# Four adapter ids packed into one integer by GpSimd and unpacked in SyncE's registers, with a new order of transfers in SyncE's list

## The chip, the cores and the metric

One core of one Trainium2 chip. The metric is the time of one execution on the device, in microseconds. The kernel is written by hand for five engines, each with a list of its own: TensorE (PE), VectorE (DVE), ScalarE (ACT), GpSimd (POOL) and SyncE (SP), which computes nothing and issues most of the transfers. The lists meet only in semaphores.

## The reference

The input x is (64, 32, 512) float32; each of the 64 batch entries has ids of its own: a session, a length, a channel count and an adapter (6 to 15). Per entry, cut to what matters:

```python
W = W_sess[session_ids]                       # first stage: small per-session layer
h = gelu(einsum('bct,bch->bht', xm, W) + b)
c = (einsum('bht,hs->bst', h, W2) + b2) * tmask
x = x + c.astype(f16) @ dequantize(qweight, qzeros, scales) + bias
# second stage: base layer and the adapter of the entry
A, Bw = lora_A_w[adapter_ids], lora_B_w[adapter_ids]
r = x @ base_weight.T + base_bias + einsum('bsr,bor->bso', einsum('bsd,brd->bsr', x, A), Bw)
H, z = r @ W.T + b, r @ A_ffn
# routing over 8 experts (softmax, top 2, maxima over the whole batch), weights p_mix
x = x + H + (z * p_mix) @ Bmat * 0.5
```

## The kernel before

The 2048 rows of x are 16 tiles of 128 rows, so a tile holds four batch entries (`BT` = 4) with up to four adapters. All of x lies in SBUF in `x_all`. The weights are multiplied together at the start: `G` is the product of the base layer and W with the identity added, `L` the product of the adapters' B side with W (`L_dram`, 512 rows, written to memory and gathered back per tile by GpSimd), and `AT` the transposed A side of all 32 adapters, split in a high and a low part. Per tile then:

- `hidden(t)`, `cond(t)`, `ffn(t)` on TensorE make the first stage, with ScalarE and VectorE between them. `hidden(t)` reads x in its plain layout: tiles 4 to 7 come by the load x2, 8 to 11 by x3, 12 to 15 by x4, and it needs the masked session weights `wsel`, which GpSimd gathers (`gather_w`) and masks (`mask_w`).
- `x_transpose(t)` on VectorE turns x for the addition. It reads a second copy of x in another layout, loaded four tiles at a time by `load_by_range(u)` (four transfers of 256 KB, u = 0 to 3, for tiles 4u to 4u + 3), into slots of `x_all` that are free at that time.
- `h_and_z(t)` on TensorE multiplies the new x with the A side of the tile's four adapters and with the part of G that the routing needs. The four adapters are brought side by side into `az_buf[t % 6]` by `fetch_az(t)`: four transfers of 64 KB each, SBUF to SBUF, from `AT` at an address that hangs on the adapter's id.
- `h_transpose`, `h_to_z` and `main(t)` finish the tile. `main(t)` is 14 products of 512 columns, its last two with the L rows from `gather_L(t)`.
- After the last tile the routing is worked out, and the results are added and stored (`FINISH`).

TensorE's list is written out by hand (lines 1307 to 1456): the products of the weights first, then `hidden(n + 1)` at the end of each iteration n, `h_and_z(n - 3)` in the midst of it. The first tile's `h_and_z(0)` stands behind `L(3)`, the last of the four blocks of L.

SyncE's list before (lines 243 to 331): loads of the weights, x0, x1, range 0 and x2; `store_L(0)`; then it waits for `s_Ap` at 4 and loads range 1; `store_L(1)`; it waits for `s_Alo` at 4 (AT is complete) and for the ids (`dma["lora"]`); `fetch_az(0)` to `fetch_az(5)`; x3; `fetch_az(6)` to `(9)`; range 2 once `s_lo` is 5 (five tiles are split by `x_lo`); `fetch_az(10)`, `(11)`; x4; `fetch_az(12)`; range 3 once `s_lo` is 9; the last three fetches; the stores of the results. `fetch_az(t)` from t = 6 on also waits until `h_and_z(t - 6)` has freed its buffer. In `fetch_az` the id is read from SBUF into a register with `value_load`, once for each of the four entries (line 295), and the transfer is issued with an address made from it (line 296).

GpSimd's list at the start: constants and masks, the load `bb_raw` (line 395), four loads of the bias (line 397), then behind `s_ids` the gathers `gather_w(0)` to `(3)`, `mask_w(0)`, the mask `hmask`, and `mask_w(1)` to `(3)`. `link` makes each operation wait for the one before it. The ids in `lora_i` come by the last of eight loads in ScalarE's queue (line 467). TensorE's `hidden(0)` waits for `mask_w(0)`.

Of the kernel before, what the change touches and what calls it, by code (L numbers as in the profile page):

```python
# [8 lines left out]
I32 = mybir.dt.int32  # L9
ALU = mybir.AluOpType  # L10
# [6 lines left out]
def adaln_ffn_program(nc, x, sess_ids, seq_lens, lora_ids, chan_counts, W_sess, b_sess, W2, b2,  # L17
# [7 lines left out]
    NT = NB * C // P  # L25
    BT = P // C
    NS, _, HID = W_sess.shape
    NA, RK, _ = lora_A.shape
    KC = D // P
# [19 lines left out]
    with ExitStack() as ctx:  # L49
        def sb(name, shape, dt):  # L50
            return ctx.enter_context(nc.sbuf_tensor(name, shape, dt))

        def sem(name):
            return ctx.enter_context(nc.semaphore(name))
# [27 lines left out]
        Rz = sb("Rz", [P, KC, ZW], F32)  # L82
        ident = sb("ident", [P, P], F32)
        lora_i = sb("lora_i", [1, NB], I32)
        m32 = sb("m32", [P, BT], F32)
        m16 = sb("m16", [P, 2, BT], F32)
        m4 = sb("m4", [P, 4, BT], F32)
# [67 lines left out]
        NAZ = len(az_buf)  # L155
# [31 lines left out]
        dma = {n: sem("dma_" + n) for n in names_dma}  # L187
# [5 lines left out]
            "ids_row", "ids_psum", "ids_ready", "dequant_done", "zero_nibbles", "zeros_f16", "fill_ready"))  # L193
        s_pool, s_chain = sem("pool_chain"), sem("dve_chain")
        s_len, s_bias, s_cc = sem("lengths_ready"), sem("bias_spread"), sem("c_biased")
        s_xtr = sem("x_transposed")
        s_xr = [sem(f"x_range_in{u}") for u in range(4)]
        s_Wtr, s_WThi, s_WTlo = sem("W_psum"), sem("WT_hi"), sem("WT_lo")
        s_Wbhi, s_Wblo, s_lBhi, s_lBlo = sem("Wb_hi"), sem("Wb_lo"), sem("lB_hi"), sem("lB_lo")
# [2 lines left out]
        s_Ap, s_Ahi, s_Alo = sem("A_psum"), sem("AT_hi"), sem("AT_lo")  # L202
# [40 lines left out]
        def _(sp):  # L243
            def load_x(name, a, b):
                sp.dma_start(x_all[:, a:b, :], x_rows[a * P:b * P, :].rearrange("(a p) t -> p a t", p=P)).then_inc(dma[name], 16)
# [9 lines left out]
            def load_by_range(u):  # L255
                for g in range(P // C):
                    sp.dma_start(x_all[C * g:C * (g + 1), RANGES[u]:RANGES[u] + 4, :].rearrange("c t (j n) -> c (t j) n", n=P),  # L257
                                 x[4 * BT * u:4 * BT * (u + 1), :, P * g:P * (g + 1)].rearrange("b c n -> c b n")).then_inc(s_xr[u], 16)
# [27 lines left out]
            def store_L(m):  # L286
                sp.wait_ge(s_Llo, m + 1)
                sp.dma_start(L_dram[m * P:(m + 1) * P, :].rearrange("p (s n) -> p s n", s=2),
                             L_st[:, m % 2, :, :].bitcast(F32)).then_inc(s_L_st[m], 16)

            def fetch_az(t):
                if t >= NAZ:
                    sp.wait_ge(s_hz, t - NAZ + 1)
                for j in range(BT):
                    a = sp.value_load(lora_i[:, BT * t + j:BT * t + j + 1], min_val=0, max_val=NA - 1)  # L295
                    sp.dma_start(az_buf[t % NAZ][:, j:j + 1].rearrange("p j k s r -> p j (k s r)").bitcast(F32),  # L296
                                 AT[:, bass.ds(a, 1)].rearrange("p a k s r -> p a (k s r)").bitcast(F32)).then_inc(s_az[t % NAZ], 16)

# [1 line left out]
            sp.dma_start(L_z_dram.rearrange("(m p) w -> p m w", p=P),  # L300
                         Lz_st.rearrange("p m s w -> p m (s w)").bitcast(F32)).then_inc(s_Lz_st, 16)
            store_L(0)
            sp.wait_ge(s_Ap, KC)
            load_by_range(1)
            store_L(1)
            sp.wait_ge(s_Alo, KC)
            sp.wait_ge(dma["lora"], 16)
            fetch_az(0)
            for t in range(1, NAZ):
                fetch_az(t)  # L310
            sp.wait_ge(s_xtr, 4)
            load_x("x3", 8, 12)
            for t in range(NAZ, NT):
                fetch_az(t)
                if t == 9:
                    sp.wait_ge(s_lo, 5)
                    load_by_range(2)
                if t == 11:
                    sp.wait_ge(s_xtr, 8)
                    load_x("x4", 12, 16)  # L320
                if t == 12:
                    sp.wait_ge(s_lo, 9)
                    load_by_range(3)

# [9 lines left out]
        def _(pool):  # L334
            count = [0]

            def link(ins):
                count[0] += 1
                ins.then_inc(s_pool, 1)
                pool.wait_ge(s_pool, count[0])  # L340
# [52 lines left out]
                    bass.IndirectOffsetOnAxis(idx_l[:, t:t + 1], 0)).then_inc(s_Lr[u], 16)  # L393

            pool.dma_start(bb_raw[:, :], bb.rearrange("(p j) -> p j", j=KC)).then_inc(dma["bb"], 16)
            for k in range(KC):
                pool.dma_start(bias_col[:, k:k + 1],
                               bias16_in.rearrange("(g k i a) -> k g i a", g=P // C, i=C, a=1)[k]).then_inc(dma["bias"], 16)
# [1081 lines left out]
```

## Time and profile before

| | us |
|---|---|
| median of 3 runs | 199.32 |
| lowest, highest | 198.28, 199.89 |
| the profiled execution | 198.78 |
| its span, first to last instruction | 197.0 |
| TensorE busy in it | 166.9 (85%) |
| VectorE, ScalarE, GpSimd busy | 133.1, 90.1, 74.5 |
| mean granted clock of TensorE | 0.939 |

The profile is of one execution; durations are taken from it and its span, and the difference of 1.8 us between span and time lies ahead of the first instruction and behind the last. A group in the timeline is a run of instructions of one line and form on one engine; the brackets behind it give the idle time of the engine ahead of it and what ended that. The source line 456 is a copy of ScalarE, 679 a two-input operation of VectorE, whatever their tiles. SyncE's register and issue instructions have no busy time on the page; the timeline of its queue and the chain of waits show them.

### The profile page before, as it was taken

To read this page: it belongs to the slowest core of one execution; us is meant where nothing else is said; L and a number is where in the kernel's file an instruction comes from. 1 tells how busy PE (TensorE), PEld (TensorE's weight loads), DVE (VectorE), ACT (ScalarE), POOL (GpSimd) and SP (SyncE) were. 2 spreads that over 40 slices of the span, in tenths; PEclk is the share of its full clock that TensorE was granted. 3 is DMA by queue.
4 is the path that set the end of the run, shared out by engine and by line. 5 is a ranking of instruction groups with operands and counts; after the bars stand their busy time and mean duration, and the time that the engine had idled before them with its cause. 6 is when DMAs were issued, how large, how long until landed. Compare 5 with 4: busy or idle time off the path is not lost.

```text
span 197.0 us, 4203 instructions
## 1 busy us (share of the span) xinstructions
PE 166.9 (85%) x1401; PEld 121.1 (61%) x1401; DVE 133.1 (68%) x324; ACT 90.1 (46%) x196; POOL 74.5 (38%) x101
## 2 busy tenths in 40 slices
PE   6969999999849697619940499999999999999993
PEld 2747644776527475507720277777778877878882
DVE  5999998867926879452700868988886465865651
ACT  0651876367716658404700547788753341006200
POOL 7986820034342538704330055641613261330000
PEclk9999999999997999966995579999999999999999
DMA  4998891999741515994269379762301247363994
GB/s 128 301 229 199 144 210 42 217 371 213 214 165 47 178 57 158 283 330 137 63 152 242 93 274 223 198 159 74 109 29 53 83 121 205 113 213 110 353 355 144
DMA packets 41726, 34.43 MB, mean 175 GB/s; under 512 B 15962, under 2 KB 33370, under 8 KB 41706
## 3 DMA queue, kind: packets, MB, share of 16 engines
q1 hardware_dynamic: 37280, 22.87, 43.8%
q0 software_dynamic: 3808, 11.09, 18.1%
q10 hardware_dynamic: 618, 0.22, 0.4%
q8 instruction: 11, 0.18, 0.4%
q14 instruction: 9, 0.07, 0.1%
HBM read 23.41 MB, written 6.55 MB: 152 GB/s over the span
## 4 chain that ended last, share of the span: by engine, by line
PE 55%; SPq 26%; issue 6%; DVE 5%; DMA 4%; ACT 1%; POOL 1%; DVEq 0%; POOLq 0%; ACTq 0%
PE ps_all L1298 21%; SPq L296 12%; SPq L295 10%; PE ps_all L1144 6%; PE ps_all L1252 4%; DMA x_all<-in_x 4%; SPq L257 4%; PE ps_all L1302 3%; PE ps_all L1224 3%; PE ps_all L1273 3%; PE ps_all L1236 2%; PE ps_all L1435 2%; PE ps_all L1271 2%; PE ps_all L1157 2%; DVE pid_f L698 2%
## 5 line engine op out<-in xcount | busy, mean ns | idle before, releaser
L1298 PE MATMUL ps_all<-G,xT_all 128*128 128x512 f32 x192 | 55.3, 423 | 0.0
L1298 PEld LDWEIGHTS ps_all<-G,xT_all 128*128 128x128 f32 x192 | 35.8, 198 | 11.6 <-issue 5.5
L370 POOL DMA_INDIRECT wsel<-in_L_cond_W_sess,idx_w x16 | 16.5, 1033 | 62.1 <-PE ps_all L1224 60.4
L532 ACT ACTIVATE gel<-ps_all,bsess 128x256 f32<-128x256 f32 x64 | 25.1, 476 | 12.1 <-PE ps_all L1224 11.3
L1224 PE MATMUL ps_all<-x_all,wsel 32*64 32x256 f32 x256 | 12.6, 450 | 15.9 <-ACT c L541 11.0
L382 POOL DMA_INDIRECT lz<-L_z_dram,idx_l x16 | 16.4, 1025 | 18.8 <-PE ps_all L1285 16.1
L391 POOL DMA_INDIRECT WT<-L_dram,idx_l x16 | 15.6, 973 | 13.7 <-PE ps_all L1302 10.1
L1252 PEld LDWEIGHTS ps_all<-cT,W 128*128 128x128 f16 x256 | 15.5, 99 | 6.7 <-issue 6.7
L679 DVE TENSOR_TENSOR xT_all<-ps_all,xT_all 64x128 fp32r<-64x128 f32 (+2 forms) x21 | 7.9, 376 | 16.4 <-ACT xT_all L456 16.1
L838 DVE STREAM_TRANSPOSE x_all<-x_all 128x512 f32<-128x512 f32 x16 | 11.2, 697 | 11.1 <-DMA x_all<-in_x 11.1
L1252 PE MATMUL ps_all<-cT,W 128*128 128x128 f16 x256 | 18.3, 225 | 0.0
L1224 PEld LDWEIGHTS ps_all<-x_all,wsel 32*64 32x64 f32 x256 | 4.2, 143 | 18.3 <-issue 17.6
L456 ACT ACTIVATE xT_all<-x_all 128x512 fp32r<-128x512 f32 x20 | 12.4, 634 | 5.7 <-DMA x_all<-in_L_cond_lora_B_w 4.8
L679 DVE TENSOR_TENSOR xT_all<-x_all,xT_all 128x512 fp32r<-128x512 f32 x20 | 13.6, 692 | 1.8 <-ACT xT_all L456 1.7
L456 ACT ACTIVATE xT_all<-ps_all 128x128 fp32r<-128x128 f32 (+1 forms) x20 | 6.8, 342 | 16.3 <-PE ps_all L1285 10.0
L456 ACT ACTIVATE x_all<-ps_all 128x512 f32<-128x512 f32 x11 | 6.3, 595 | 16.8 <-DVE x_all L838 11.0
L541 ACT ACTIVATE c<-ps_all,b2col 128x512 f16<-128x512 f32 x16 | 11.0, 688 | 4.7 <-PE ps_all L1236 4.6
L1144 PE MATMUL ps_all<-WT,Wbs 128*128 128x512 f32 x48 | 12.5, 405 | 0.3 <-DVE Wbs L679 0.3
L1302 PE MATMUL ps_all<-WT,xT_all 128*128 128x512 f32 x32 | 10.4, 407 | 2.1 <-DMA WT<-L_dram,idx_l 2.1
L456 ACT ACTIVATE f<-ps_all 128x512 f16<-128x512 f32 x16 | 9.6, 598 | 5.7 <-PE ps_all L1252 5.6
L1177 PE MATMUL ps_all<-WT,xT_all 128*128 128x512 f32 x48 | 12.0, 399 | 0.0
L376 POOL TENSOR_SCALAR wsel<-wsel,mch 128x64 f32<-128x64 f32 x16 | 10.7, 670 | 3.2 <-DMA wsel<-in_L_cond_W_sess,idx_w 2.6
(193 smaller groups left out, 298.9 us busy)
## 6 DMA issues: line engine op xcount, KB each, us to landing
x_all<-in_x SPq DMA_DIRECT2D x16, 256.0 KB, 5.6
out<-x_all SPq DMA_DIRECT2D x15, 256.0 KB, 2.7
x_all<-in_x SPq DMA_DIRECT2D x3, 1024.0 KB, 8.1
Wbs<-AT SPq DMA_DIRECT2D x40, 64.0 KB, 2.5
az<-AT SPq DMA_DIRECT2D x24, 64.0 KB
x_all<-in_L_ffn_W SPq DMA_DIRECT2D x2, 512.0 KB, 4.4
x_all<-in_L_cond_base_weight SPq DMA_DIRECT2D x4, 256.0 KB, 6.5
x_all<-in_L_cond_lora_B_w SPq DMA_DIRECT2D x4, 256.0 KB, 7.7
```

The source lines that it names most:

```text
L295: a = sp.value_load(lora_i[:, BT * t + j:BT * t + j + 1], min_val=0, max_val=NA - 1)
L296: sp.dma_start(az_buf[t % NAZ][:, j:j + 1].rearrange("p j k s r -> p j (k s r)").bitcast(F32), AT[:, bass.ds(a, 1)].rearrange("p a k s r - ...
L370: nc.gpsimd.indirect_dma_start(wsel[:, u, :], None, W_sess.rearrange("s c h -> (s c) h"), bass.IndirectOffsetOnAxis(idx_w[:, t:t + 1], 0)) ...
L382: nc.gpsimd.indirect_dma_start(lz[:, t % 2, :].bitcast(F32), None, L_z_dram, bass.IndirectOffsetOnAxis(idx_l[:, t:t + 1], 0)).then_inc(s_l ...
L456: return nc.scalar.activation(dst, src, ACT.Copy)
L532: nc.scalar.activation(gel[:, j, :], ps[j][:, 0:TH], ACT.Gelu, bias=bsess[:, BT * t + j:BT * t + j + 1]).then_inc(s_gelu, 1)
L679: return nc.vector.tensor_tensor(o, a, bb_, op)
L1144: last = mm(G_bank[k][:, :], Wbs[:, a, j, k * P:(k + 1) * P], WT[:, c, j, :], start=j == 0 and q == 0, stop=False, skip_group_check=True)
L1224: last = mm(ps[j][HID * q:HID * (q + 1), 0:TH].rearrange("h (m e) -> h m e", e=2), wsel[rows, t % NW, :], x_all[rows, t, :].rearrange("c ( ...
L1252: last = mm(ps_f[:, k * P:(k + 1) * P], W16[:, c, k * P:(k + 1) * P], cT, start=c == 0, stop=c == KC - 1)
L1298: mm(dst, xT_all[:, t, a * KC + j, :], G[:, c, j, :], start=i == 0, stop=False, skip_group_check=True)
L1302: last = mm(dst, xT_all[:, t, NX - 1, :], L_rows[:, t % NW, i - NP, :], start=False, stop=i == NP + 1, skip_group_check=True)
```

## The change

GpSimd makes one integer per tile out of its four adapter ids, id0 + 32 id1 + 1024 id2 + 32768 id3, for all 16 tiles at once in `lora_pk` (one partition, 16 elements, seven linked operations behind a wait for the ids). SyncE loads that integer once per tile, and gets each id with a shift and a mask in a register. It waits for `s_pk` in place of `dma["lora"]`. In SyncE's list range 1 goes behind `store_L(1)` and `fetch_az(0)`, x3 behind `fetch_az(2)` (before: `(5)`), range 2 behind `fetch_az(4)` (`(9)`), x4 behind `fetch_az(7)` (`(11)`), range 3 behind `fetch_az(9)` (`(12)`); their waits are the same, but for the one for `s_Ap`, which is left out: the wait for `s_Alo` at 4, now ahead of range 1, implies it.

```diff
+        lora_pk = sb("lora_pk", [1, NT], I32)
@@ SyncE
             def fetch_az(t):
                 if t >= NAZ:
                     sp.wait_ge(s_hz, t - NAZ + 1)
+                packed = sp.value_load(lora_pk[:, t:t + 1], min_val=0, max_val=NA ** BT - 1)
                 for j in range(BT):
-                    a = sp.value_load(lora_i[:, BT * t + j:BT * t + j + 1], min_val=0, max_val=NA - 1)
+                    a = (packed >> 5 * j) & (NA - 1)
                     sp.dma_start(...)
...
             store_L(0)
-            sp.wait_ge(s_Ap, KC)
-            load_by_range(1)
             store_L(1)
             sp.wait_ge(s_Alo, KC)
-            sp.wait_ge(dma["lora"], 16)
+            sp.wait_ge(s_pk, 1)
             fetch_az(0)
-            for t in range(1, NAZ):
+            load_by_range(1)
+            for t in range(1, NT):
                 fetch_az(t)
-            sp.wait_ge(s_xtr, 4)
-            load_x("x3", 8, 12)
-            for t in range(NAZ, NT):
-                fetch_az(t)
-                if t == 9:
+                if t == 2:
+                    sp.wait_ge(s_xtr, 4)
+                    load_x("x3", 8, 12)
+                if t == 4:
                     sp.wait_ge(s_lo, 5)
                     load_by_range(2)
-                if t == 11:
+                if t == 7:
                     sp.wait_ge(s_xtr, 8)
                     load_x("x4", 12, 16)
-                if t == 12:
+                if t == 9:
                     sp.wait_ge(s_lo, 9)
                     load_by_range(3)
@@ GpSimd, between bb_raw and the loads of the bias
+            pool.wait_ge(dma["lora"], 16)
+            ids4 = lora_i[:, :].rearrange("a (t j) -> a j t", j=BT)
+            link(nc.gpsimd.tensor_copy(lora_pk[:, :], ids4[:, BT - 1, :]))
+            for j in range(BT - 2, -1, -1):
+                link(nc.gpsimd.tensor_scalar(lora_pk[:, :], lora_pk[:, :], NA, None, ALU.mult))
+                last = nc.gpsimd.tensor_tensor(lora_pk[:, :], lora_pk[:, :], ids4[:, j, :], ALU.add)
+                if j > 0:
+                    link(last)
+            last.then_inc(s_pk, 1)
```

## Rows read from the trace of the kernel before

**Rows 1.** The page: span, and TensorE's busy tenths in 40 slices.

```profile
span 197.0 us, 4203 instructions
...
PE   6969999999849697619940499999999999999993
```

**Rows 2.** Timeline of TensorE: start, us, line, tiles, count, [idle before <-releaser].

```profile
18.99 0.70 PE L1224 MATMUL ps_all<-x_all,wsel 32*64 32x256 f32 x16
...
56.93 0.60 PE L1273 MATMUL ps_all<-az,xT_all 128*128 128x256 f32 x3 [3.37 <-issue]
...
68.69 0.60 PE L1273 MATMUL ps_all<-Wbs,xT_all 128*128 128x256 f32 x3 [1.86 <-DMA Wbs<-AT]
...
72.50 0.52 PE L1273 MATMUL ps_all<-Wbs,xT_all 128*128 128x256 f32 x3
...
79.71 0.73 PE L1302 MATMUL ps_all<-WT,xT_all 128*128 128x512 f32 x2 [2.07 <-DMA WT<-L_dram,idx_l]
...
87.78 1.16 PE L1224 MATMUL ps_all<-x_all,wsel 32*64 32x256 f32 x16 [4.79 <-DMA x_all<-in_x]
...
111.31 1.16 PE L1224 MATMUL ps_all<-x_all,wsel 32*64 32x256 f32 x16 [10.74 <-ACT c L541]
...
118.85 0.71 PE L1224 MATMUL ps_all<-x_all,wsel 32*64 32x256 f32 x16
...
124.19 0.71 PE L1224 MATMUL ps_all<-x_all,wsel 32*64 32x256 f32 x16
```

**Rows 3.** Timeline of SyncE's queue: start and duration of groups of issues.

```profile
40.10 6.14 SPq L257 DMA_DIRECT2D x_all<-in_x  x4
...
60.39 19.00 SPq L296 DMA_DIRECT2D Wbs<-AT  x16
79.44 0.59 SPq L245 DMA_DIRECT2D x_all<-in_x  x1
...
99.65 2.19 SPq L257 DMA_DIRECT2D x_all<-in_x  x4
```

**Rows 4.** Two stretches: engines' busy us (instructions), then PEclk, DMA share, GB/s.

```profile
57.00:62.00 5.00, 5.00 (x57) 3.26 (x58) 2.12 (x6) 1.58 (x4) 0.00 (x0) 0.66 0.24 67
87.80:92.50 4.70, 4.70 (x26) 3.23 (x27) 0.24 (x1) 2.12 (x6) 2.43 (x3) 0.52 0.60 193
```

**Rows 5.** The chain that ended last, in order of time: start, us, what.

```profile
53.38 0.49 SPq L296
...
101.35 7.63 DMA x_all<-in_x
```

**Rows 6.** Lines 296 and 295 by instruction: min/median/max ns, first and last start.

```profile
L296 SPq FUSED_REGOPS  x64: 51/51/51, 49.5 to 133.0; - x64
L296 SPq DMA_DIRECT2D Wbs<-AT x40: 494/494/1168, 60.4 to 133.1; - x40
...
L295 SPq TENSOR_LOAD <-lora_i x64: 262/268/857, 48.4 to 132.5; - x64
L295 SPq FUSED_REGOPS  x64: 152/152/192, 49.1 to 132.8; - x64
```

**Rows 7.** Timeline of VectorE: the low half of L's second block.

```profile
43.48 0.69 DVE L679 TENSOR_TENSOR xT_all<-ps_all,xT_all 128x512 fp32r<-128x512 f32 x1 [1.10 <-ACT xT_all L456]
```

**Rows 8.** Timeline of GpSimd in the first 22 us.

```profile
2.45 0.19 POOL L344 TENSOR_SCALAR_AFFINE_SELECT m<-m 128x8 f32<-128x8 f32 x1
...
7.83 2.79 POOL L397 DMA_DIRECT2D bias_col<-in_L_ffn_bias  x4
10.92 1.06 POOL L370 DMA_INDIRECT wsel<-in_L_cond_W_sess,idx_w  x1 [0.30 <-issue]
...
17.67 0.51 POOL L376 TENSOR_SCALAR wsel<-wsel,mch 128x64 f32<-128x64 f32 x1 [1.52 <-DMA wsel<-in_L_cond_W_sess,idx_w]
...
21.84 0.59 POOL L346 TENSOR_SCALAR_AFFINE_SELECT rowsel<-rowsel 128x4 f32<-128x4 f32 x1
```

**Rows 9.** Timeline of ScalarE's queue: the load of the adapter ids.

```profile
4.68 0.48 ACTq L467 DMA_DIRECT2D lora_i<-in_itok_B  x1
```

More of the change, by code:

```diff
@@ L195, in adaln_ffn_program @@
         s_len, s_bias, s_cc = sem("lengths_ready"), sem("bias_spread"), sem("c_biased")
-        s_xtr = sem("x_transposed")
+        s_xtr, s_pk = sem("x_transposed"), sem("ids_packed")
         s_xr = [sem(f"x_range_in{u}") for u in range(4)]
```

## The prediction

> **What bounds the kernel now.** I read the page first, its 40 slices of 4.9 us [rows 1]: TensorE is near 9 tenths from the fourth slice to the tenth and again from the 24th on, and the digits between jump from 9 to 0. The timeline of TensorE says what stands there, by the idle time ahead of a group [rows 2]. Between 53 and 112 us it stands still five times: 3.37 us before `h_and_z(0)` at 56.93, 1.86 before `h_and_z(2)` at 68.69, 2.07 before the L rows of `main(0)` at 79.71, 4.79 before `hidden(8)` at 87.78, and 10.74 before `hidden(9)` at 111.31. After that a tile takes 5.34 us (118.85 to 124.19) with TensorE busy all along. So the kernel has two regimes: from about 112 us the bound is TensorE, and between 53 and 112 it is something else.
>
> The chain of waits names it: from 40 to 101 us it runs through SyncE's queue, lines 257, 295 and 296 [rows 3, 5]. SyncE isn't slow in computing; it is slow in issuing. The load for range 2 goes out at 99.65 [rows 3] and its last DMA takes until 109.0 [rows 5]; the transpose of tile 8, and through ScalarE's and TensorE's order `hidden(9)`, wait for it. What it needed (`s_lo` at 5) was long there; it stood behind `fetch_az(0)` to `fetch_az(9)` in the list. The same goes for x3, issued at 79.44 behind `fetch_az(5)`, for which `hidden(8)` stands.
>
> The granted clock of two stretches shows a second price [rows 4]: behind the 3.37 us stop TensorE runs at 0.66 of full clock for 5 us, behind the 4.79 us stop at 0.52 for 4.7 us (near the lower level, 1.2 GHz). The first tile behind the 10.74 us stop takes 7.54 us (111.31 to 118.85) where the next takes 5.34 [rows 2].
>
> **SyncE's list, cheaper.** Today each of 64 adapter ids costs one load of a register from SBUF (268 ns), two register operations (152 and 51), an assert and the DMA issue (494) [rows 6]: 0.97 us without the assert. The four tiles from 60.39 took 19.00 us [rows 3], 4.75 a tile or 1.19 an id, so the assert and the gaps between the instructions are 0.22, some 40 ns at each. Of the 1.19 the address is 0.09 and the issue 0.53 with their gaps; load, first operation and assert are the other 0.57, and after the change a tile has them once; and four times an unpacking, the address and the issue. The trace shows no shift and mask in a register. Bounds: 51 ns with its gap (0.09) if it is one operation like the address, 2 x 0.19 if two like the 152 ns one; I take 0.14, nearest to the cheap row, since both are plain arithmetic on a register. So 0.57 + 4 x (0.14 + 0.09 + 0.53) = 3.6 us a tile, bounds 3.4 and 4.6. That is 1.15 us less per tile; where TensorE's 5.34 us a tile is the bound it is hidden and worth nothing, and it counts only in the first tiles.
>
> What a load costs decides little here: the trace has 268 ns [rows 6]. The Trainium skill, "DMA: Bandwidth & Descriptors", section "Latency and other measured facts", puts a floor of about 600 ns under a tensor load, which would make the saving 3 x 0.6 = 1.8 us a tile. The trace doesn't agree with it, and the sum keeps the measured load.
>
> **SyncE's list, reordered.** `store_L(1)` no longer stands behind the four loads of range 1, which take 6.14 us from 40.10 [rows 3]. It needs `s_Llo` 2, there at 44.17 [rows 7], so `fetch_az(0)` starts at about 44.7, its last issue begins at 47.8, not at 53.38, and ends at 48.3. Its data were used 3.55 us after that issue began (53.38 to 56.93) [rows 2, 5], so they are there at 51.3, ahead of the 53.56 (56.93 - 3.37) at which TensorE wants them: the 3.37 us stop goes. Then, without shifts at the start (next part): range 1 at 48.3 to 50.3, `fetch_az(1)` to 53.9, `fetch_az(2)` to 57.5, x3 at about 58.3 (it waits for the transpose of tile 3), `fetch_az(3)` to 62.4, `fetch_az(4)` to 66, range 2 at 68 to 70 (it waits for `x_lo(4)`; both waits are placed by VectorE's order, which moves with TensorE), `fetch_az(5)` to 74, `fetch_az(6)`, `fetch_az(7)`, x4 at 81. TensorE without its stops and its slow clock (priced below) wants az(2) at 68.69 - 3.37 - 1.86 - 1.7 = 61.8, az(3) 3.8 us on (as 68.69 to 72.50) at 65.6, x3 at 87.78 - 6.9 - 4.79 = 76.1, `hidden(9)` at 111.31 - 6.9 - 4.79 - 2.3 - 10.74 = 86.6 and so range 2 some 2.3 us ahead of that (109.0 to 111.31), at 84.3. x3 then has 17.8 us and range 2 has 16 where they took 8.3 (79.44 to 87.78) and 9.35. A shift of the start moves both sides alike. So the stops of 4.79 and 10.74 go, and that of 1.86. Removed: 3.37 + 1.86 + 4.79 + 10.74 = 20.8 us.
>
> With them the slow clock: 5.00 x 0.34 = 1.7, 4.70 x 0.48 = 2.3, and 7.54 - 5.34 = 2.2: 6.2 us. Together 27.0.
>
> The 2.07 us for the L rows stay: the gather stands on GpSimd behind a gather that waits for `hidden(6)`, so it moves with TensorE. It will now have range 2 beside it, and az(3) lands only about when it is wanted, behind x3 in the same queue. Below nothing excludes a free ride (0); above, each could cost 2 to 3 us. I take 1.3 for both.
>
> **The packing on GpSimd.** Seven linked operations on one partition and 16 elements, behind a wait for `dma["lora"]`, and ahead of the four bias loads (2.79 us) and of `gather_w(0)` [rows 8]. What is queued behind it: the four gathers of W_sess, `mask_w(0)`, the mask `hmask`. `hidden(0)` waits for `mask_w(0)`, which ended at 18.18; TensorE began `hidden(0)` at 18.99 [rows 2], so 0.8 us are covered, and past that every us stops TensorE, which is busy from there to 53 [rows 1] and passes it on to the end. When the ids land the trace doesn't show: issued at 4.68 [rows 9], earliest before GpSimd is free at 7.83 (no wait), latest by the 6.75 us which the gather for `mask_w(0)` took (10.92 to 17.67), 11.4. I take 4 us, 8.7. An operation: above, the small mask at 21.84, 0.59 us, 0.67 with a gap; below, the mask at 2.45, 0.19; I take 0.4, between them, since VectorE is busy beside it as it was at 21.84 and the elements are fewer. So 2.8 for seven (1.3 to 4.7). Then `gather_w(0)` starts at 8.7 + 2.8 + 2.8 + 0.3 = 14.6 instead of 10.92, and the mask ends at 14.6 + 6.75 + 0.51 = 21.9 if the gather takes as long as before, 20.6 if it meets a little less traffic. Shift: 1.6 to 2.9, I take 2.5. Bounds: 0 (no wait, short operations, a landing in 4 us: 18.6), and 7.4 (11.4 + 4.7 + 3.1 + 7.3 = 26.5).
>
> **The sum.** 197.0 - 27.0 + 1.3 + 2.5 = 173.8 us of span. The profiled execution took 198.78 for its 197.0, the median of the runs is 199.32, so 2.3 above the span: 176.1.
>
> **Rivals.** (a) The start costs more: the ids land late or GpSimd is slow on integers, the shift is 4 to 7.4 us, and a stop of such a length may also cost 2 us of clock, as those of 3.37 and 4.79 did: 178 to 183. For it speaks the 6.75 us of a gather of small rows at that time; against it that the ids are one row of 256 bytes. (b) Transfers now stand in a row: `fetch_az(1)`, `(3)` and `(5)` are issued right behind 1 MB each. If those land only when the megabyte has (8.3 us after issue for x3), az(3) comes at 58.3 + 8.3 + 1 = 67.6, 2 us late, az(1) and az(5) up to 1 to 2 us late each, the L rows 2 more; with a fall of the clock 6 to 8 us over the forecast's 1.3: 181 to 183. The Trainium skill has the rule for it ("DMA: Bandwidth & Descriptors", section "Queues, rings and completion order": descriptors are consumed in ring order on each DMA engine, though completion isn't ordered); by it az(3) lands behind x3, without it 3.55 us after its last issue. The trace leaves it open, as in it no short transfer is wanted soon behind a long one. (c) The unpacking costs as much as what it replaces (4.6 us a tile): reordering alone then brings the large stops down, but az(2) comes at about 64, az(3) and (4) after it 2 us late each: 180. (d) The other sign: mechanism (b) at all five places (az(1), (3), (5), (8), (10)). It decides from (201.3 - 176.1) / 5 = 5 us of stop at each; az(8) and (10) are issued over 10 us ahead of their use, and the megabytes of x3 and range 2 took 8.3 and 9.35, so I give it little.
>
> **Chances.** Forecast (172 to 178): 0.60. (a) 0.15, (b) 0.12, (c) 0.06, (d) 0.03; the rest, 0.04, for a better outcome than 172: with a shift of 0, no 1.3 and no stop for the L rows it is 199.3 - 27.0 - 2.07 = 170.2. The range from 171.5 to 184 takes in the forecast, (a), (b) and (c). Of the outcomes only (d) and a mishap of the kind in (b) that costs three times as much come near the old time: faster by over 1% 0.95, within 1% (what a measurement of this kernel can tell from no change) 0.02, slower 0.03.
>
> **What would show each step.** Of the changed kernel: 16 register loads, and about 3.6 us from one fetch to the next where nothing waits; no chain of SyncE's queue between 50 and 100 us; `h_and_z(0)` at 53.6 plus the shift with no idle time before it; `hidden(8)` and `hidden(9)` with none; `hidden(0)` at about 21.5, no longer 18.99, with a stop of about 2.5 us; a clock of 1.0 from 20 us on; the stop for the L rows still 2 to 4 us. The forecast is wrong if the start shifts by more than 4 us, if `h_and_z(1)` or `(3)` stand for a DMA for over 2 us, or if the tiles 5 to 9, which ran apart from each other before, take clearly more than 5.34 us once they are back to back.

## The result and the profile after

| | before | after |
|---|---|---|
| median of 3 runs, us | 199.32 | 186.72 |
| ratio, 95% interval | | 0.936 (0.926 to 0.946) |
| the profiled execution, its span | 198.78, 197.0 | 186.72, 185.0 |
| mean granted clock | 0.939 | 0.972 |

The change takes 6.4% off. The prediction had 176.1 us (171.5 to 184.0): the sign is right, the size is not; half of the gain it reckoned with isn't there. Now and then an execution of a kernel takes 1.5% or more longer than its shortest; the ratios leave such executions out, the medians don't. The changed kernel's page, its span and the 40 slices (4.6 us each) of TensorE, its clock and the DMA engines:

```profile
span 185.0 us, 4178 instructions
...
PE   6869169999999978889699996999999999999993
...
PEclk9999969999999999699999997999999999999999
DMA  3899990029957988399995596624304064673993
```

Against [rows 1] the zeros and fours in the middle are gone, but a 1 stands in the fifth slice, at 18 to 23 us, and in the middle the DMA engines are at 8 or 9 in slices 14 to 16 (60 to 74 us) and at 9 in slices 18 to 21 (79 to 97 us). The timeline of TensorE in the changed kernel, the groups that answer to [rows 2] and every other one with over 0.5 us of idle time ahead of it:

```profile
24.70 1.16 PE L1233 MATMUL ps_all<-x_all,wsel 32*64 32x256 f32 x16 [5.66 <-POOL wsel L376]
...
60.17 0.52 PE L1282 MATMUL ps_all<-az,xT_all 128*128 128x256 f32 x3
...
66.88 0.60 PE L1282 MATMUL ps_all<-az,xT_all 128*128 128x256 f32 x3 [1.19 <-DMA az<-AT]
...
73.84 0.33 PE L1288 MATMUL ps_all<-ident,hm 128*128 128x128 f32 x1 [0.76 <-DVE hm L688]
...
75.41 0.84 PE L1282 MATMUL ps_all<-Wbs,xT_all 128*128 128x256 f32 x3 [0.54 <-issue]
...
82.76 0.73 PE L1311 MATMUL ps_all<-WT,xT_all 128*128 128x512 f32 x2 [0.82 <-DMA WT<-L_dram,idx_l]
...
85.97 0.71 PE L1233 MATMUL ps_all<-x_all,wsel 32*64 32x256 f32 x16
...
89.56 0.38 PE L1294 MATMUL ps_all<-lz,xT_all 128*128 128x64 f32 x2 [1.40 <-DMA lz<-L_z_dram,idx_l]
...
98.30 0.71 PE L1233 MATMUL ps_all<-x_all,wsel 32*64 32x256 f32 x16
...
112.80 0.38 PE L1294 MATMUL ps_all<-lz,xT_all 128*128 128x64 f32 x2 [1.64 <-DMA lz<-L_z_dram,idx_l]
```

What is to be seen, in order of time. `hidden(0)` starts at 24.70, 5.7 us later than in [rows 2], behind a stop of 5.66 us that ends with GpSimd's mask. `h_and_z(0)` follows the work before it without a stop (60.17 for 56.93). Then come six small stops: 1.19 before `h_and_z(1)`, for az(1); 0.76 before `h_transpose(2)`, for a mask of VectorE; 0.54 before `h_and_z(3)`, for which the row names no cause; 0.82 for the L rows; and 1.40 and 1.64 before `h_to_z`, which waits for the small gather into `lz`. `h_and_z(2)`, for which [rows 2] have 1.86, has no stop. The stops of 4.79 and 10.74 us in [rows 2] have no successor: `hidden(8)` (85.97) and `hidden(10)` (98.30) follow at once. The group at 111.31 in [rows 2], which the prediction called `hidden(9)`, is `hidden(10)`; the numbers it took from the row hold, the name doesn't.

In a ledger, kernel before less kernel after: 3.2 us behind at `h_and_z(0)`'s start (60.17 to 56.93), 13.0 ahead at `hidden(10)` (111.31 to 98.30), 12.0 ahead at the end (197.0 to 185.0). Seven stretches of the changed kernel (busy us of PE, PEld, DVE, ACT and POOL with their instructions, then TensorE's granted clock, the DMA engines' busy share and GB/s):

```profile
24.70:30.00 5.30, 5.30 (x44) 3.38 (x44) 1.88 (x4) 3.13 (x7) 4.33 (x10) 0.71 0.58 142
30.00:60.20 30.20, 29.94 (x287) 19.11 (x272) 24.29 (x51) 20.61 (x42) 6.23 (x8) 1.00 0.57 158
60.20:73.80 13.60, 11.70 (x138) 8.13 (x136) 10.96 (x27) 8.74 (x21) 5.85 (x8) 1.00 0.95 269
73.80:80.00 6.20, 5.62 (x61) 3.92 (x61) 4.07 (x10) 2.85 (x7) 4.24 (x5) 0.72 0.54 133
80.00:112.80 32.80, 28.94 (x353) 20.69 (x337) 27.58 (x64) 23.19 (x53) 18.29 (x20) 1.00 0.90 242
112.80:117.00 4.20, 4.20 (x34) 3.09 (x35) 1.76 (x5) 1.18 (x4) 3.36 (x3) 0.59 0.42 122
117.00:133.60 16.60, 16.60 (x211) 12.36 (x209) 13.63 (x33) 13.33 (x30) 5.23 (x7) 1.00 0.46 130
```

Behind the first stop the clock is at 0.71 for 5.3 us, behind the last at 0.59 for 4.2; the loads and gathers keep the DMA engines 0.95 and 0.90 busy from 60 to 74 and from 80 to 113 us.

GpSimd's start, the timeline that answers to [rows 8]:

```profile
11.52 0.54 POOL L398 COPY lora_pk<-lora_i 1x16 int32<-1x16 int32 x1 [3.69 <-DMA lora_i<-in_itok_B]
12.16 0.26 POOL L400 TENSOR_SCALAR lora_pk<-lora_pk 1x16 int32<-1x16 int32 x1
...
12.81 0.70 POOL L400 TENSOR_SCALAR lora_pk<-lora_pk 1x16 int32<-1x16 int32 x1
...
14.16 0.72 POOL L400 TENSOR_SCALAR lora_pk<-lora_pk 1x16 int32<-1x16 int32 x1
14.96 0.44 POOL L401 TENSOR_TENSOR lora_pk<-lora_pk,lora_i 1x16 int32<-1x16 int32 x1
...
18.83 1.29 POOL L370 DMA_INDIRECT wsel<-in_L_cond_W_sess,idx_w  x1 [0.30 <-issue]
...
23.19 0.94 POOL L370 DMA_INDIRECT wsel<-in_L_cond_W_sess,idx_w  x1 [0.30 <-issue]
24.19 0.46 POOL L376 TENSOR_SCALAR wsel<-wsel,mch 128x64 f32<-128x64 f32 x1
```

The ids land at 11.5 us, 6.8 us after their issue [rows 9]; GpSimd has waited 3.69 us for them. The seven operations take until 15.4, 3.9 us. The four gathers start at 18.83 in place of 10.92, the mask at 24.19 in place of 17.67. And the row that says when `hidden(0)` can go is no longer a landing: the mask follows the issue of the fourth gather with nothing between.

SyncE's list did what the change is for. Lines 298 and 295 by instruction (min/median/max ns, first and last start), and two groups of its timeline:

```profile
L298 SPq ALU_OP  x112: 32/37/51, 52.8 to 128.0; - x112
L298 SPq FUSED_REGOPS  x64: 46/46/77, 52.9 to 128.1; - x64
...
L295 SPq TENSOR_LOAD <-lora_pk x16: 262/274/930, 51.7 to 124.8; - x16
...
76.66 1.92 SPq L258 DMA_DIRECT2D x_all<-in_x  x4
...
83.03 6.98 SPq L298 DMA_DIRECT2D az<-AT  x8
```

16 loads in place of 64; an id costs two operations of 37 ns (the first of a tile only one) and one of 46 ahead of the issue, and two tiles take 6.98 us, 3.5 a tile (predicted 3.6). Range 2 goes out at 76.66 in place of 99.65.

### The profile page after: what moved, and what is told of

It is laid out like the page before. It is cut to its first block, busy times and chain, and to the rows that moved or that the text cites. A ratio compares the mean times of both kernels' runs of the same rounds, so it can differ in the third digit from the quotient of the medians.

```text
span 185.0 us, 4178 instructions
## 1 busy us (share of the span) xinstructions
PE 166.1 (90%) x1401; PEld 120.2 (65%) x1401; DVE 133.8 (72%) x324; ACT 90.8 (49%) x196; POOL 76.5 (41%) x108
## 4 chain that ended last, share of the span: by engine, by line
PE 62%; DMA 13%; POOL 7%; issue 6%; SPq 5%; DVE 3%; ACTq 2%; ACT 1%; DVEq 0%; POOLq 0%
PE ps_all L1307 22%; DMA lz<-L_z_dram,idx_l 6%; PE ps_all L1261 6%; PE ps_all L1282 4%; PE ps_all L1233 4%; PE ps_all L1153 4%; PE ps_all L1245 4%; DMA lora_i<-in_itok_B 4%; PE ps_all L1311 4%; PE ps_all L1186 3%; PE ps_all L1280 3%; DMA az<-AT 3%; POOL wsel L370 3%; SPq L298 3%; PE ps_all L1444 2%
## 5 line engine op out<-in xcount | busy, mean ns | idle before, releaser
L1307 PE MATMUL ps_all<-G,xT_all 128*128 128x512 f32 x192 | 52.8, 409 | 0.0
L1307 PEld LDWEIGHTS ps_all<-G,xT_all 128*128 128x128 f32 x192 | 34.2, 189 | 10.6 <-issue 4.8
L541 ACT ACTIVATE gel<-ps_all,bsess 128x256 f32<-128x256 f32 x64 | 25.1, 476 | 12.9 <-PE ps_all L1233 11.5
L382 POOL DMA_INDIRECT lz<-L_z_dram,idx_l x16 | 16.9, 1056 | 20.4 <-PE ps_all L1294 17.7
L1261 PE MATMUL ps_all<-cT,W 128*128 128x128 f16 x256 | 17.8, 221 | 0.0
L1233 PE MATMUL ps_all<-x_all,wsel 32*64 32x256 f32 x256 | 11.8, 423 | 5.7 <-POOL wsel L376 5.7
L1153 PE MATMUL ps_all<-WT,Wbs 128*128 128x512 f32 x48 | 13.3, 427 | 0.3 <-DVE Wbs L688 0.3
L688 DVE TENSOR_TENSOR c<-c,mask 128x512 f16<-128x512 f16 x16 | 6.8, 424 | 8.9 <-ACT c L550 8.7
L688 DVE TENSOR_TENSOR x_all<-x_all,f 128x512 f32<-128x512 f32 x16 | 11.2, 700 | 0.5
L1245 PE MATMUL ps_all<-gel,W2s 64*32 64x256 f32 x256 | 11.4, 415 | 0.0
L1153 PEld LDWEIGHTS ps_all<-WT,Wbs 128*128 128x128 f32 x48 | 9.2, 204 | 3.2 <-issue 1.5
```

The source lines that it names most:

```text
L382: nc.gpsimd.indirect_dma_start(lz[:, t % 2, :].bitcast(F32), None, L_z_dram, bass.IndirectOffsetOnAxis(idx_l[:, t:t + 1], 0)).then_inc(s_l ...
L541: nc.scalar.activation(gel[:, j, :], ps[j][:, 0:TH], ACT.Gelu, bias=bsess[:, BT * t + j:BT * t + j + 1]).then_inc(s_gelu, 1)
L688: return nc.vector.tensor_tensor(o, a, bb_, op)
L1153: last = mm(G_bank[k][:, :], Wbs[:, a, j, k * P:(k + 1) * P], WT[:, c, j, :], start=j == 0 and q == 0, stop=False, skip_group_check=True)
L1233: last = mm(ps[j][HID * q:HID * (q + 1), 0:TH].rearrange("h (m e) -> h m e", e=2), wsel[rows, t % NW, :], x_all[rows, t, :].rearrange("c ( ...
L1245: last = mm(ps[q][C * g:C * (g + 1), TH:D].rearrange("s (j n) -> s j n", j=BT), W2s[half, :], gel[half, :, HID * g:HID * (g + 1)], start=T ...
```

## The experiments

All are compared with the kernel before on the same chip, in 3 rounds. The chip is not the same for all, so to compare them with each other I give the ratio to the kernel before: one hundredth is 2 us. `e1_pack_late` is the base of those from `e6_az1_first` on.

### Where the start goes

**e1_pack_late**: the packing behind the last mask of the start.

```diff
             pool.dma_start(bb_raw[:, :], ...)
-            pool.wait_ge(dma["lora"], 16)
-            ...                                   # the seven operations
...
             nc.gpsimd.tensor_tensor(rowsum[:, 2:3], ...).then_inc(s_rowsel, 1)
+            pool.wait_ge(dma["lora"], 16)
+            ...
```

> The changed kernel with one edit: GpSimd's seven packing operations and their wait for the ids stand behind the last mask of the start, about 23 us, instead of ahead of the bias loads. Theory (start): the packing costs 6.8 us because hidden(0) began at 24.70 and not 18.99 (5.7 us) and the clock fell behind that stop (1.1 us), and all of it reaches the end. Then hidden(0) is back at 19.0 and the time is 186.7 - 6.8 = 179.9 us (178.5 to 181). Rival (transfers): between 60 and 113 us the DMA engines are 0.90 to 0.95 busy and set the pace; then the 6.8 us come back as longer stops for az and lz before 113 us, and the time stays at 184 to 187.

Measured: 179.44 us, ratio 0.900 (0.895 to 0.905), against 0.936. `hidden(0)` is back at 19.0, the first gather at 10.93. The rival, that the transfers eat the gain, falls: 7 us came back for one block moved. The place of the packing, not the packing, cost the changed kernel some 7 us.

**e4_ids_early**: the packing in its place, the load of the ids ahead of six others in ScalarE's queue (third of nine loads; it is the ninth in the kernel before, not the eighth).

```diff
+            act.dma_start(lora_i[:, :], row(lora_ids)).then_inc(dma["lora"], 16)
             act.dma_start(fA[:, :, :], ...)
...
-            act.dma_start(lora_i[:, :], row(lora_ids)).then_inc(dma["lora"], 16)
```

> The changed kernel with the load of the ids third in ScalarE's queue and not eighth, so issued at about 1.6 us and not at 4.68; the packing stays in its place. Theory: the wait of 3.69 us goes and the seven operations (3.9 us) stay: gather_w(0) at about 15.2 and not 18.83, hidden(0) at 21 to 22, 183 to 184 us. Rival (the ids land late wherever they are issued, because the DMA engines are full of the weights then): the wait stays above 2 us and the time above 185.

Measured: median 180.99, the runs spread from 178.09 to 184.06, so there is no interval. The trace is clearer than the time. GpSimd there:

```profile
7.77 0.20 POOL L398 COPY lora_pk<-lora_i 1x16 int32<-1x16 int32 x1
...
8.71 0.26 POOL L400 TENSOR_SCALAR lora_pk<-lora_pk 1x16 int32<-1x16 int32 x1
...
9.69 0.21 POOL L401 TENSOR_TENSOR lora_pk<-lora_pk,lora_i 1x16 int32<-1x16 int32 x1
...
13.00 1.28 POOL L370 DMA_INDIRECT wsel<-in_L_cond_W_sess,idx_w  x1 [0.31 <-issue]
...
19.15 0.45 POOL L376 TENSOR_SCALAR wsel<-wsel,mch 128x64 f32<-128x64 f32 x1 [0.87 <-DMA wsel<-in_L_cond_W_sess,idx_w]
```

No wait at all, and the seven operations take 2.1 us, not 3.9: so my expectation overrated them. `hidden(0)` starts at 19.65, a stop of 0.64. Of the 5.7 us only 0.6 are the operations' own, if they start at 7.8.

**e11_wait_only**: the operations late, but the wait for the ids ahead of the bias loads, with nothing else there.

```diff
             pool.dma_start(bb_raw[:, :], ...)
+            pool.wait_ge(dma["lora"], 16)      # beside e1_pack_late
```

> Base is e1_pack_late, the seven operations stay late, but GpSimd waits for the ids at the place of the change, ahead of the bias loads. The wait ends at about 11.5 us, as in the changed kernel. By the prediction's way of reckoning gather_w(0) starts at 11.5 + 2.8 + 0.3 = 14.6 and the mask ends at 14.6 + 6.75 + 0.5 = 21.9, a shift of 2.9 us. By the runs so far a gather issued later lands faster (6.1 us from 13.0, under 5.4 from 18.8) and the last gather's issue sets the mask: 14.6 + 5.3 = 19.9, then 0.5, hidden(0) at 20.5, a shift of 1.5 us: 181 us, and not 182.3.

Measured: 179.22 to 186.39 us, median 184.29, no interval; the profiled execution (184.63) was one of three longer ones. Its start, from the timelines of GpSimd and TensorE:

```profile
12.01 2.79 POOL L398 DMA_DIRECT2D bias_col<-in_L_ffn_bias  x4 [4.20 <-DMA lora_i<-in_itok_B]
...
16.54 2.97 POOL L370 DMA_INDIRECT wsel<-in_L_cond_W_sess,idx_w  x1 [0.30 <-issue]
...
22.68 0.71 PE L1235 MATMUL ps_all<-x_all,wsel 32*64 32x256 f32 x16 [3.64 <-POOL wsel L376]
```

`hidden(0)` is 3.7 us late, not 1.5. But 2.0 of the 3.7 are the second gather, which took 2.97 us where it takes 1.0 in the other traces above, and nothing here says why; the fourth execution, 179.22, was as short as those of `e1_pack_late`. So what the wait costs by itself stays open. What `e4_ids_early` shows is that the block costs 0.6 us when its ids are there and 5.7 when GpSimd has to wait for them: 5.1 of the 5.7 hang on the late ids, in part through the operations, which then also run longer.

### Which part of the change brings what

**e2_order_only** (new order, one load per id), **e3_pack_only** (packing at the changed place, old order), **e5_pack_late_old_order** (packing late, old order). Against the changed kernel, the kernel before, and `e1_pack_late`:

```diff
# e2_order_only
-                packed = sp.value_load(lora_pk[:, t:t + 1], ...)
-                    a = (packed >> 5 * j) & (NA - 1)
+                    a = sp.value_load(lora_i[:, BT * t + j:BT * t + j + 1], ...)
-            sp.wait_ge(s_pk, 1)
+            sp.wait_ge(dma["lora"], 16)
# e3_pack_only: the same lines the other way round, and in GpSimd's list
             pool.dma_start(bb_raw[:, :], ...)
+            pool.wait_ge(dma["lora"], 16)
+            ...                                # the seven operations
# e5_pack_late_old_order
-            load_by_range(1)
-            for t in range(1, NT):
+            sp.wait_ge(s_Ap, KC)
+            load_by_range(1)                   # ahead of fetch_az(0), no longer behind it
-            for t in range(1, NT):
+            for t in range(1, NAZ):
+                fetch_az(t)
+            ...                                # the rest as before
```

> The new order of transfers alone: nothing is packed, SyncE loads each id from SBUF into a register as before (1.19 us an id). Theory: the order brings the gain and the packing's cheaper list little, so the start is back at 18.99 and the fetches of 4.75 us a tile come late for tiles 2 to 4 only: 2 to 5 us of stops more than with the packing moved out of the way, 182 to 185 us. Rival (the list counts): with 4.75 us a tile the list is again the bound, the stops before h_and_z(2), (3) and (4) come to over 6 us and each brings the low clock: 188 us or more, worse than the changed kernel.

> The kernel before with the packing alone, at the place the change gives it; the order of transfers is the old one. Theory: the start loses 6.8 us, SyncE's list gains about 1.3 us a tile (from the changed kernel: 2.93 to 3.5 us for a tile's four fetches where it took 4.75), so range 2, behind ten fetches, goes out at 99.65 - 13 + 6.8 = 93.5 and the stop at hidden(10) shrinks; 192 to 196 us. Rival (packing is free, the late parts are the order's): hidden(0) at 19.0 and range 2 at 86.7: 185 to 188 us.

> The kernel before with the packing alone, behind the last mask of the start, and the old order of transfers: the fourth corner beside before (199.3), new order alone (190.0) and both (179.4). Theory: the start's 6.8 us of e3_pack_only (194.8) go, 188 us (187 to 189.5), so that either part alone brings 9 to 11 us and together 20. Rival: with the start early the transfers, not the start, set the pace, and the time stays at 192 to 195.

| median us (ratio) | ids loaded singly | packed, at the change's place | packed late |
|---|---|---|---|
| old order | 199.3 | 194.82 (0.975) | 186.60 (0.941) |
| new order | 190.03 (0.953) | 186.72 (0.936) | 179.44 (0.900) |

`e3_pack_only` and the theory of the start agree, and the last column is 7 to 8 us below the one before it in both orders. `e2_order_only` came out in the rival's range, but not with its stops: in place of over 6 us before `h_and_z(2)` to `(4)` there are 3.34 before `h_and_z(1)`, whose fetch is late in the list (its last issue begins at 60.84), and 5.99 before the L rows, whose gather goes out at 77.87 beside range 2 (77.69) and takes 8.44 us. The second isn't the list's doing.

```profile
64.00 0.98 PE L1272 MATMUL ps_all<-az,xT_all 128*128 128x256 f32 x3 [3.34 <-DMA az<-AT]
...
86.36 1.22 PE L1301 MATMUL ps_all<-WT,xT_all 128*128 128x512 f32 x2 [5.99 <-DMA WT<-L_dram,idx_l]
```

So packing is worth 12.7 us in the old order and 10.6 in the new, the order 9.3 without packing and 7.2 with it. The two parts overlap by 2 us, or by 1.2 reckoned with the ratios, which is within their intervals.

### What is late in the middle

With the start mended the span of `e1_pack_late` is 176.1 in its profiled execution, the shortest of four, 6 us above the 170.0 that the prediction's sum has without shift and extra stops. It has the six stops of the changed kernel at the same places: 0.97 (az(1)), 0.77, 0.59 (`h_and_z(3)`), 0.76 (L rows), 1.88 and 1.10 (lz). I tried first to mend two of them.

**e6_az1_first**, **e7_lz_first**, **e8_both**:

```diff
             fetch_az(0)
+            fetch_az(1)                    # e6, e8
             load_by_range(1)
-            for t in range(1, NT):
+            for t in range(2, NT):
...
             for n in range(NT + 4):
+                if n == 4:
+                    pool.wait_ge(s_Lz_st, 16)
+                if n >= 4:
+                    gather_lz(n - 4)       # e7, e8: ahead of gather_w and mask_w
                 if n + NW < NT:
                     gather_w(n + NW)
...
-                if n == 4:
-                    pool.wait_ge(s_Lz_st, 16)
...
-                if n >= 4:
-                    gather_lz(n - 4)
```

> Base is e1_pack_late (span 176.1). fetch_az(1) goes ahead of the four loads of range 1. Theory (queue): az(1) landed 5.25 us after its last issue because it stood behind 1 MB in the same queue; now it lands in about 3.5 us and is there early, the stop of 0.97 before h_and_z(1) is gone, 178 to 179 us. Rival (engines full, whatever the queue): the DMA engines are 0.95 busy in that stretch, so something else lands later in its place (az(2), or range 1 for the transpose of tile 4) and the time stays at 179.4 or grows.

> Base is e1_pack_late. In each pass of GpSimd's loop gather_lz(n - 4) is issued ahead of gather_w(n + 4) and mask_w(n + 3), no longer behind them; it waits only for an h_to_z long done. Theory: the stops of 1.88 and 1.10 us before h_to_z are a lead of about 4 us against a landing of 5 to 6.4 us beside a load of 1 MB; with the lead over 6 us both go, and with them the slow clock behind: 3 to 5 us less, 175 to 176.5. Rival: the L rows or wsel, issued behind it, become the late ones and the time stays within 1 us of 179.4.

> e1_pack_late with both edits, az(1) ahead of range 1 and gather_lz first. If both theories hold the effects add: 174 to 175.5 us, with a clock of 1.0 throughout. If the DMA engines are the bound in that stretch, no better than the better of the two.

Measured: 186.38 (0.943, 0.932 to 0.955), 183.97 (0.925, 0.916 to 0.933) and 185.62 (0.934, 0.920 to 0.948), all slower than their base. The stop aimed at in `e6_az1_first` did go; in its place az(2) came 5.65 us after its last issue and the L rows took 7.5. In `e7_lz_first` the gather into lz that went out at 72.41 took 9.57 us, so the lead was used up at once, and a stop of 5.47 came before `h_and_z(5)`. The row names no cause for that stop; the tile's four fetches stand right behind range 2 in SyncE's list. TensorE's timeline of both, and the links of the two chains of waits:

`e6_az1_first`:

```profile
65.20 0.98 PE L1284 MATMUL ps_all<-Wbs,xT_all 128*128 128x256 f32 x3 [2.85 <-DMA Wbs<-AT]
...
80.98 1.22 PE L1313 MATMUL ps_all<-WT,xT_all 128*128 128x512 f32 x2 [4.08 <-DMA WT<-L_dram,idx_l]
...
59.46 5.65 DMA Wbs<-AT
...
73.41 7.52 DMA WT<-L_dram,idx_l
```

`e7_lz_first`:

```profile
88.51 0.98 PE L1283 MATMUL ps_all<-Wbs,xT_all 128*128 128x256 f32 x3 [5.47 <-issue]
...
72.41 9.57 DMA lz<-L_z_dram,idx_l
```

Neither forecast came: where one transfer was brought forward, others came later, by more than was won.

**e12_x3_later**: x3 behind `fetch_az(3)`, range 2 behind `fetch_az(5)`.

```diff
-                if t == 2:
+                if t == 3:
...
-                if t == 4:
+                if t == 5:
```

> Base is e1_pack_late. x3 goes behind fetch_az(3), not (2), and range 2 behind fetch_az(5), not (4): an attempt at a better order. Theory (full DMA engines): az(3) no longer has x3 ahead of it and the gathers of the first L rows meet az(5) and not range 2; range 2 goes out at about 73 and is wanted at about 84. One or two stops of under 1 us go: 177.5 to 179. Rival: as with az(1) first, what moves back lands late and stops TensorE for longer than it frees: over 181.

Measured: 181.13, ratio 0.900 (0.893 to 0.908): no gain over the base.

Then I took bytes away, all with the same instructions, order and waits. These kernels leave data out: the tiles whose part of x or L isn't loaded compute on what lies in the buffers, so only their times mean something. **e9_small_ranges**, **e10_small_x**, **e13_all_x_small** (both), **e14_small_L**, **e15_all_small** (everything). The edits:

```diff
# e9, e13, e15
-    x_all[C*g:C*(g+1), RANGES[u]:RANGES[u] + 4, :] ... x[4*BT*u:4*BT*(u+1), ...]
+    x_all[C*g:C*(g+1), RANGES[u]:RANGES[u] + nt, :] ... x[4*BT*u:4*BT*u + nt*BT, ...]   # nt = 1 for u > 0
# e10, e13, e15
-    load_x("x3", 8, 12)        load_x("x4", 12, 16)
+    load_x("x3", 8, 9)         load_x("x4", 12, 13)
# e14, e15
-    L_rows[:, u, :, :] ... , L_dram        # gather_L
+    L_rows[:, u, 0, 0:2 * ZW] ... , L_z_dram
```

> Base is e1_pack_late. Ranges 1, 2 and 3 (the second copy of x, 512-byte pieces) load the first of their four tiles only, 256 KB for 1 MB each; the other twelve tiles are transposed from what lies in the buffer. Same instructions, waits and order. Theory (full DMA engines): the late az, lz and L rows of e1_pack_late (stops of 0.97, 0.59, 0.76, 1.88, 1.10 us and a low clock behind) are the price of 1 MB loads beside small transfers; with 2.25 MB less between 49 and 100 us at least three of them go and the time falls by 3 to 5 us, 174.5 to 176.5. Rival (lead): the small transfers are simply issued too late and land in 3 to 4 us either way; the stops stay, 178.5 to 180.

> Base is e1_pack_late. x3 and x4 (plain copy, 2 KB pieces) load the first of their four tiles only, 256 KB for 1 MB each; the rest of those tiles is what lies in the buffer. If bytes count, 1.5 MB less bring two thirds of what e9_small_ranges brings, 2 to 3 us. If the small pieces of the range loads are what fills the engines, this brings under 1 us: x3 and x4 have a quarter of the packets of a range.

> Base is e1_pack_late. Ranges 1 to 3 and x3 and x4 all load one tile of four (3.75 MB less between 49 and 100 us); the other tiles are what lies in the buffers. Open is what makes az, lz and the L rows late. Theory (loads of x): with all of them cut, the stops before 110 us fall to the 0.8 us for h_transpose and perhaps the L rows: 173 to 175 us. Rival (L traffic, 0.5 MB a gather and two stores of 0.5 MB by GpSimd): the stop for the L rows and one for az stay at 1 to 3 us, 175.5 to 178.

> Base is e1_pack_late. The sixteen gathers of L rows fetch 512 bytes a row from L_z_dram in place of 4 KB from L_dram (64 KB for 512 KB each), so that the rows of main's last two products are wrong; all else is as it was, the loads of x at full size. Theory (loads of x): the stops for az (0.97, 0.59) stay, that of the L rows goes as it lands sooner, lz stays: 177 to 179 us. Rival (L traffic): the stops for the L rows and lz (0.76, 1.88, 1.10) go: 174 to 176 us.

> Both cuts together on the base e1_pack_late. Theory (full DMA engines, whatever fills them): no transfer is late but az(1) or az(2) beside the stores of L, the time is within 2 us of the prediction's sum without a shift, 173.6 less 1.3 less 1.5 for the L rows: 171 to 173.5 us. Rival (lead): stops for az and lz of 1 us and more stay without any large transfer beside them, 175 us or more.

| | median us | ratio (95%) | DMA engines, 49 to 110 us |
|---|---|---|---|
| e1_pack_late | 179.44 | 0.900 (0.895 to 0.905) | 0.84 |
| e9_small_ranges | 177.69 | 0.879 (0.871 to 0.887) | 0.66 |
| e10_small_x | 179.54 | 0.901 (0.895 to 0.907) | 0.74 |
| e13_all_x_small | 176.49 | 0.885 (0.879 to 0.891) | 0.57 |
| e14_small_L | 175.93 | 0.881 (0.874 to 0.887) | 0.72 |
| e15_all_small | 172.20 | 0.861 (0.854 to 0.869) | 0.42 |

```profile
35.32 0.66 PE L1201 MATMUL ps_all<-ident,x_all 128*128 128x128 f32 x4 [0.23 <-DVE AT L690]
...
64.73 0.60 PE L1284 MATMUL ps_all<-Wbs,xT_all 128*128 128x256 f32 x3 [1.87 <-issue]
...
49.00:110.00 61.00, 59.04 (x704) 43.06 (x703) 53.25 (x124) 45.16 (x103) 33.90 (x38) 0.97 0.42 121
```

The rows are those of `e15_all_small` (173.99 us in this execution, its longest) with idle time ahead after 12.2 us, and its stretch from 49 to 110. All six stops are gone, with the lead in both lists unchanged. In their place stands one that neither the changed kernel nor `e1_pack_late` has, 1.87 us before `h_and_z(2)`. Two rows of `e13_all_x_small` (175.11 us, its shortest), the only stops it has after 34 us:

```profile
63.28 0.60 PE L1284 MATMUL ps_all<-Wbs,xT_all 128*128 128x256 f32 x3 [1.83 <-issue]
...
74.63 0.73 PE L1313 MATMUL ps_all<-WT,xT_all 128*128 128x512 f32 x2 [2.52 <-DMA WT<-L_dram,idx_l]
```

With only the loads of x cut, which go out on SyncE's queue, both stops for lz are gone, and lz is gathered on GpSimd's. So for lz a lead that is too short isn't the cause by itself, nor is the order in one queue: what all queues together ask of the DMA engines is. For az(1) and az(3) the order in the queue isn't ruled out, as range 1 and x3, which stand ahead of them, were cut too. The new stop before `h_and_z(2)` is in every run that lost the one before `h_and_z(1)`: 2.85 in `e6_az1_first`, 3.46 in `e8_both`, 1.93 in `e9_small_ranges`, 1.83 and 1.87 in the last two. Three of the five rows name a cause, az(2) in two and an operation of VectorE in `e8_both`; TensorE gets there sooner than in `e1_pack_late`. It stays with the engines at 0.42, so for az(2) too short a lead, or GpSimd's two stores of L beside it, is not ruled out.

By the ratios, loads of x and gathers of L have about equal shares: 0.015 for the one (3 us), 0.019 for the other (4 us), 0.039 together (8 us). `e13_all_x_small` and `e14_small_L` both landed in the range of the rival that lays the lateness to L, yet the loads of x have a gain of their own. The cuts of x in parts were less clear: `e10_small_x` brings nothing, though the engines fall from 0.84 to 0.74, which by its expectation speaks for the small pieces of the range loads and not for bytes; `e9_small_ranges` has 0.021 and `e13_all_x_small`, which cuts more, 0.015, so differences below about 0.01 say nothing here. Bytes against pieces stays open.

## Why the prediction was wrong

**Right.** The stops of [rows 2] and their cause: of the five, four are gone (3.37, 1.86, 4.79 and 10.74), and the low clock behind them (60 to 74 and 80 to 113 us are at 1.00). The list at 3.6 us a tile (3.5). The stop for the L rows stays, if smaller (0.82 for 2.07). `fetch_az(0)` in time, and x3 and range 2 too: nothing waits for either. And the place of both losses: rivals (a) and (b) named the start and the row of transfers, and both came at once, where the chances had counted each alone. (a) had a shift of 4 us and more, and 5.7 came. (b) had 6 to 8 us above the 1.3, and 7.1 came, but by luck: it had them from az(1), az(3), az(5) and the L rows, and there only 1.19, 0.54, nothing and 0.82 came. One of the prediction's own signs of being wrong was seen, a start that shifts by more than 4 us; the clock isn't 1.0 from 20 us on either.

**Wrong, first step: "I take 4 us, 8.7" and "Shift: 1.6 to 2.9, I take 2.5".** The term is 6.6 us (`h_and_z(0)` at 60.17 in place of 53.56): `hidden(0)` 5.7 later, and 0.9 more. The clock at 0.71 for 5.3 us costs 1.5 by itself, so some 0.6 came back on the way, 0.24 of it a stop at 49.91 in the kernel before that has no successor. The first gather started 4.2 us later than the 14.6 of the prediction: 2.8 for the ids, 1.0 for the operations, 0.4 for the bias loads. The ids landed at 11.5, the end that I had bounded by the gather of [rows 8] (11.4) and then discounted because the transfer is 256 bytes; it took 6.8 us all the same. The operations took 3.9 us and not 2.8: line 400 takes 0.26 us at 12.16 and 0.70 and 0.72 at 12.81 and 14.16, while VectorE's operations on two inputs run, and 0.24 to 0.26 in `e4_ids_early`, where it runs from 8.07 to 9.6 us. The two long ones end at 13.51 and 14.88, each some 0.15 us behind the end of the operation that VectorE had begun before them, in its timeline:

```profile
12.71 0.67 DVE L688 TENSOR_TENSOR WT<-ps_all,WT 128x512 fp32r<-128x512 f32 x1
...
14.05 0.67 DVE L688 TENSOR_TENSOR WT<-ps_all,WT 128x512 fp32r<-128x512 f32 x1
```

The Trainium skill, "SBUF — State Buffer", section "SBUF: two separate sides", has a lock on the port that these two engines share, held for a whole instruction by the one that starts first. The ends above agree with it; but the page has VectorE take the lock in a 2-port mode or with two inputs in SBUF, and here one of the two inputs is in PSUM (`ps_all`). No run here took VectorE's work away, so the lock isn't shown to be the cause. One thing went the other way: the gather of 6.75 us, which I added to the start of the first, didn't count any more, since the four gathers' issue (5.3 us) ended after the first had landed. That gave 1.4 us back.

**Wrong, second step: "I take 1.3 for both".** The term is 8.4 us: stops of 1.19, 0.76, 0.54, 0.82, 1.40 and 1.64, 6.35 together, less the 2.07 for the L rows that the sum had kept, and 3.3 of clock (5.62 x 0.28 behind the 0.76 and 0.54, 4.20 x 0.41 behind the 1.64), and 0.8 that I can't place. The split between the two terms is good to some 2 us: in `e1_pack_late`, without the first, the second is 6.1. I had looked for late transfers at az and the L rows alone, by their place behind the loads or beside them. The two largest are for lz, a gather of 64 KB that has a list of its own on GpSimd and was never waited for before. Its lead over its use is about 5 us, and it landed in 3.2 us before (the median) and in 5.3 and 6.4 where TensorE now waits for it. What I should have asked is not what stands in one queue but what all of them together ask of the DMA engines once the stops are gone. Over the whole kernel little changes, 34.4 MB in 185 us for the same 34.4 in 197, but from 60 to 74 us the engines are at 0.95, and they were at 0.31 there before.

**The ring rule** (the Trainium skill, "DMA: Bandwidth & Descriptors", section "Queues, rings and completion order": descriptors are consumed in ring order on each DMA engine) was a rival's. With az(1) ahead of range 1 its stop went, which agrees; but lz was late from another queue, and its stops went when only SyncE's loads were cut (`e13_all_x_small`). So ring order alone isn't what happened. For az(1) it isn't ruled out.

**Chances.** 0.95 for faster by over 1% was borne out; the range missed by 2.7 us because two rivals with 0.27 together were not taken together.

## What to carry to other kernels

At the head of an engine's list count the new wait before the new work: here seven operations of 0.25 us cost 0.6 us with their input there and 5.7 behind a wait for it, for a value wanted 30 us later, and moved behind the start's last mask the same block makes this kernel 179.4 us, 4% below the change as it was made. And when a bound goes away, sum up the transfers of all queues over the shorter time: where the engines came to 0.9 busy here, small transfers took 5 to 9.6 us, and the three reorderings tried first only chose which one came late.

## What was not expected

- Packed and unpacked in a register, an id costs SyncE 0.12 us (two operations of 37 ns and one of 46) ahead of its issue, beside one load for each tile; loaded from SBUF 0.47 (268, 152 and 51 ns). Both are without the gaps between instructions.
- The small gathers' landing varies threefold with the traffic: 3.2 us in the median before, 9.57 at the worst in `e7_lz_first`.
- In 8 of the 17 profiled executions the clock was low at 12 to 17 us, with the same work before it: the first twelve products of `G_products` took 4.3 to 5.5 us in those and 3.0 in the others, `e1_pack_late`, before and after among them. That is 1.3 to 2.5 us which no edit explains; it bears on any comparison of two single traces here. `e7_lz_first`, `e8_both`, `e10_small_x`, `e14_small_L` and `e15_all_small` are among the eight.
